# Attention weights of a quantum-style DLRM tower: 32-row VectorE multiplications replaced by selector products on TensorE

### What does this kernel compute?

```python
ar = jnp.einsum('bhnd,bhmd->bhnm', qr, kr) + jnp.einsum('bhnd,bhmd->bhnm', qi, ki)
ai = jnp.einsum('bhnd,bhmd->bhnm', qi, kr) - jnp.einsum('bhnd,bhmd->bhnm', qr, ki)
mag = jnp.sqrt(ar ** 2 + ai ** 2 + 1e-08) * HD ** (-0.5)
w = jax.nn.softmax(mag, axis=-1)
out_r = jnp.einsum('bhnm,bhmd->bhnd', w, vr)    # the same for out_i with vi
attn_r = out_r @ Wo_r.T + bo_r
...             # interference of the tokens, measurement, and a top MLP over [z, r_x]
```

### What does the change do?

The reciprocal multiplication is done in place for all 128 partitions, still token-major. A second VectorE multiplication spreads the result into `w_blocks`: for each group g, four column blocks, of which a partition of token n keeps only block n (`token_rows` is 1 there and 0 elsewhere). Four TensorE products, one for each group, with a shifted slice of a 0/1 selector (`spread`) as the stationary matrix, add up into one 128x32 tile of PSUM, and VectorE copies that to `w_att` (`take_weights`). `w_att` now holds two chunks in turn, with the head outside the token. On TensorE the four products stand at a fixed place in the order: for chunk 0 behind the values, for chunk 1 in the middle of a key product of chunk 3, for chunk 2 behind the third `turn_o` and ahead of `top_x(1)`, for chunk 3 behind `top_x(3)` and ahead of `project_out(0, (2,))`.

```diff
@@ softmax (VectorE)
-                mag_g = sm[:, 2, :].rearrange("p (g h m) -> p g h m", g=GROUPS, h=2)
-                inv_g = mx[:, :].rearrange("p (g h) -> p g h", g=GROUPS)
-                for g in range(GROUPS):
-                    for n in range(N):
-                        src, dst = slice(n * 32, n * 32 + 32), slice(g * 32, g * 32 + 32)
-                        a = c.step(dve.tensor_tensor(
-                            w_att[dst, n, :, 2 * ft:2 * ft + 2].rearrange("p m h -> p h m"), mag_g[src, g],
-                            inv_g[src, g].unsqueeze(2).broadcast_to([32, 2, N]), ALU.mult))
-                c.wait(a)
+                if ft:
+                    dve.wait_ge(S["spread_done"], ft)
+                c.wait(c.step(dve.tensor_tensor(m1, mag, mx[:, :].unsqueeze(2).broadcast_to([P, 8, N]), ALU.mult)))
+                dve.tensor_tensor(w_blocks[:, :, :, :], sm[:, 0, :].rearrange("p (g x) -> p g x", g=GROUPS).unsqueeze(2)
+                                  .broadcast_to([P, GROUPS, N, 2 * N]),
+                                  token_rows[:, :].unsqueeze(1).unsqueeze(3).broadcast_to([P, GROUPS, N, 2 * N]), ALU.mult)\
+                   .then_inc(S["blocks_ready"], 1)
+
+            def take_weights(ft):
+
+                dve.wait_ge(S["spread_done"], ft + 1)
+                a = dve.tensor_copy(w_att[:, ft % 2], spread_place(ft))
+                a.then_inc(S["w_att_taken"], 1)
+                dve.wait_ge(S["w_att_taken"], ft + 1)
@@ attend (VectorE)
-                    w = w_att[:, n, :, 2 * ft:2 * ft + 2].unsqueeze(3).broadcast_to([P, N, 2, HD])
+                    w = w_att[:, ft % 2, n].rearrange("p (h m) -> p m h", h=2).unsqueeze(3).broadcast_to([P, N, 2, HD])
@@ VectorE's order (take_weights(ft) stands ahead of attend(2 * ft) in each chunk)
             softmax(0)
             for h in range(2 * V_I + 7, 2 * V_I + 9):
                 split_lo(h // 2, (h % 2,))
+            take_weights(0)
             attend(0)
             attend(1)
...
@@ TensorE
+            def spread_weights(ft):
+
+                if ft == 0:
+                    pe.wait_ge(S["spread_made"], 1)
+                elif ft == 1:
+                    pe.wait_ge(S["w_att_taken"], 1)
+                elif ft == 3:
+                    pe.wait_ge(S["o_rest"], 5)
+                pe.wait_ge(S["blocks_ready"], ft + 1)
+                for g in range(GROUPS):
+                    mm = pe.matmul(spread_place(ft).rearrange("p n x -> p (n x)"), spread[:, 96 - 32 * g:224 - 32 * g],
+                                   w_blocks[:, g].rearrange("p n x -> p (n x)"), start=g == 0, stop=g == GROUPS - 1)
+                mm.then_inc(S["spread_done"], 1)
@@ TensorE's order
-                    query_key(ft, idx)
+                    query_key(ft, idx, 1 if (ft, idx) == (3, 1) else None)
...
+                    spread_weights(0)
             top_x(0)
             score(DT - 1)
             for t in range(3):
                 turn_o(t)
+            spread_weights(2)
             top_x(1)
             top_x(2)
             turn_o(3)
+            pe.wait_ge(S["w_att_taken"], 3)
             project_out(0, (0, 1))
             turn_o(4)
             top_x(3, (0, 1))
             turn_o(5)
             top_x(3, (2, 3))
+            spread_weights(3)
             project_out(0, (2,))
             project_out(1, (0, 1, 2), (0, 1))
             turn_o(6)
```

More of the change, by code:

```diff
@@ L160, in build_program @@
         sc = sb("scores", [P, DT, N, 2, 2, N])
-        w_att = sb("w_att", [P, N, N, H])
+        w_blocks = sb("w_blocks", [P, GROUPS, N, 2 * N])
+        w_att = sb("w_att", [P, 2, N, 2 * N])
+        token_rows = sb("token_rows", [P, N])
+        spread = sb("spread", [P, P + 3 * 32])
         sm = sb("softmax", [P, 4, 32])
@@ L242, in build_program @@
         names = """cols_loaded vecs_loaded ids_loaded bias_loaded rows_loaded gathered out_stored
-            ident_step ident_made consts sel_ready neg_made
+            ident_step ident_made spread_zeroed spread_made blocks_ready spread_done w_att_taken consts sel_ready neg_made
             x_hi_ready x_lo_ready w_hi_ready w_lo_ready w_used
@@ L281, in fill_bank, with spread_place @@
             return bank(f % 3)
+        def spread_place(ft):
+            return bank((3, 3, 4, 2)[ft])[:, 0:32].rearrange("p (n x) -> p n x", n=N)
         def turn_bank(t):
@@ L351, in _ @@
             pool.memset(eps[:, :], EPS_LN).then_inc(S["consts"], 1)
+            pool.memset(spread[:, :], 0.0).then_inc(S["spread_zeroed"], 1)
             pool.dma_start(vecs[:, :, :], vecs_in).then_inc(S["vecs_loaded"], 16)
@@ L872, in _ @@
             c.step(dve.tensor_reduce(mask[:, :], ident[:, :].rearrange("p (n b) -> p b n", b=32), AX.X, ALU.add))
+            c.step(dve.tensor_reduce(token_rows[:, :], ident[:, :].rearrange("p (n b) -> p n b", b=32), AX.X, ALU.add))
+            c.wait(c.k)
+            dve.wait_ge(S["spread_zeroed"], 1)
+            dve.tensor_copy(spread[:, 96:128], mask[:, :]).then_inc(S["spread_made"], 1)
             for u in range(V_I + 1):
@@ L903, in _ @@
             softmax(1, lambda: split_lo(SPLIT - 1, (1,)))
+            take_weights(1)
             attend(2)
@@ L907, in _ @@
             softmax(2, lambda: extract(3, (0, 1)), lambda: extract(3, (2, 3)))
+            take_weights(2)
             attend(4, (0, 1))
@@ L910, in _ @@
             softmax(3, lambda: (o_low(3), o_low(4)), lambda: o_low(5))
+            take_weights(3)
             attend(6)
@@ L1006, in values, with query_key @@
                 mm.then_inc(S["proj_done"], 1)
-            def query_key(ft, idx):
+            def query_key(ft, idx, between=None):
                 f, h = query_key_fill(ft, idx), 2 * qk_unit_of(ft) + idx // 2
@@ L1018, in query_key @@
                                        start=kt + j == 0, stop=kt == 3 and j == 2)
+                    if between is not None and kt == 1:
+                        spread_weights(between)
                 mm.then_inc(S["proj_done"], 1)
@@ L1038, in turn_o @@
                     pe.wait_ge(S["proj_free"], FILLS)
+                if t == 6:
+                    pe.wait_ge(S["w_att_taken"], 4)
                 if t >= 3:
```

### Where does the old version spend its time?

One profiled execution on the slowest core, in us unless ns is written; L12 is line 12 of the kernel. 1 busy time (PEld: TensorE's weight loads), 2 busy tenths in 40 slices (PEclk: granted clock), 3 DMA queues, 4 the chain that ended last, 5 costly groups with the idle time before them and its releaser, 6 DMA issues.

```text
span 468.6 us, 5111 instructions; the slowest of 8 cores (462.0 to 468.6 us)
## 1 busy us (share of the span) xinstructions
PE 426.7 (91%) x1938; PEld 340.8 (73%) x1938; DVE 317.4 (68%) x475; ACT 277.7 (59%) x399; POOL 23.2 (5%) x29
## 2 busy tenths in 40 slices
PE   2488989989999999999999999997979999999991
PEld 1365767867788777887688878774768888889971
DVE  2376977968995897886733697799882259548410
ACT  3365866899889997776758686751544322140430
POOL 2300000000000000000000000000000124131000
PEclk9999998999999998999999999998999999999996
DMA  7999999999999999999945022200095344210000
GB/s 189 272 335 301 348 333 343 327 342 328 329 343 339 338 323 341 339 337 336 339 162 182 0 90 91 90 1 1 10 287 196 115 156 179 92 45 1 1 0 0
DMA packets 14224, 95.85 MB, mean 205 GB/s; under 512 B 1876, under 2 KB 1892, under 8 KB 2932
## 3 DMA queue, kind: packets, MB, share of 16 engines
q1 hardware_dynamic: 13832, 94.94, 60.7%
q0 software_dynamic: 368, 0.59, 0.5%
HBM read 95.52 MB, written 0.00 MB: 204 GB/s over the span
## 4 chain that ended last, share of the span: by engine, by line
PE 40%; DMA 30%; DVE 17%; ACT 8%; issue 3%; SPq 0%; DVEq 0%; ACTq 0%
DMA raw<-w1r 11%; DMA raw<-w1i 7%; PE low_banks L1017 6%; DMA raw<-w2i 6%; DVE w_lo L659 6%; PE high_banks L1102 6%; PE high_banks L1108 6%; PE low_banks L1004 4%; DMA raw<-w_split 3%; DMA raw<-w2r 3%; PE high_banks L968 3%; PE low_banks L968 3%; ACT w_hi L379 3%; DVE att_tmp L767 2%; DVE w_att L753 2%
## 5 line engine op out<-in xcount | busy, mean ns | idle before, releaser
L659 DVE TENSOR_TENSOR w_lo<-raw,w_hi 128x1024 fp32r<-128x1024 f32 x144 | 169.6, 1220 | 60.5 <-ACT w_hi L379 60.2
L379 ACT CAST w_hi<-raw 128x1024 fp32r<-128x1024 f32 x144 | 143.3, 1047 | 45.5 <-DMA raw<-w1r 16.8
L968 PE MATMUL low_banks<-w_hi,x_hi 128*128 128x512 f32 x64 | 28.2, 441 | 20.4 <-DVE w_lo L659 20.2
L968 PE MATMUL high_banks<-w_hi,hs 128*128 128x512 f32 x128 | 42.2, 405 | 0.4 <-DVE w_lo L659 0.4
L968 PE MATMUL low_banks<-w_hi,hs 128*128 128x512 f32 x128 | 41.9, 400 | 0.5 <-DVE w_lo L659 0.5
L1017 PE MATMUL low_banks<-hs,w_hi 128*128 128x512 f32 x128 | 39.8, 392 | 0.0
L968 PEld LDWEIGHTS low_banks<-w_hi,x_hi 128*128 128x128 f32 x64 | 12.9, 201 | 29.0 <-DVE w_lo L659 15.0
L968 PEld LDWEIGHTS low_banks<-w_hi,hs 128*128 128x128 f32 x128 | 24.0, 188 | 7.9 <-DVE w_lo L659 2.4
L1102 PE MATMUL high_banks<-raw,a_re 128*128 128x256 f32 x128 | 29.0, 380 | 0.4 <-ACT a_re L494 0.4
L968 PEld LDWEIGHTS high_banks<-w_hi,hs 128*128 128x128 f32 x128 | 24.7, 193 | 6.4 <-DVE w_lo L659 0.8
L968 PE MATMUL high_banks<-w_hi,x_hi 128*128 128x512 f32 x64 | 26.8, 418 | 1.6 <-DVE w_lo L659 1.6
(11 more groups left out here) (180 smaller groups left out, 740.4 us busy)
## 6 DMA issues: line engine op xcount, KB each, us to landing
raw<-w1i SPq DMA_DIRECT2D x16, 1024.0 KB, 15.4
raw<-w2r SPq DMA_DIRECT2D x16, 1024.0 KB, 13.6
raw<-w2i SPq DMA_DIRECT2D x16, 1024.0 KB, 15.2
raw<-w_plain SPq DMA_DIRECT2D x16, 1024.0 KB, 6.0
raw<-w1r SPq DMA_DIRECT2D x15, 1024.0 KB, 16.9
raw<-w_split SPq DMA_DIRECT2D x8, 1024.0 KB, 15.7
z<-x SPq DMA_DIRECT2D x4, 256.0 KB, 16.8
raw<-w1r SPq DMA_DIRECT2D x2, 512.0 KB, 7.0
```

The lines of the kernel that those rows point to most:

```text
L379: act.copy(words(h)[0], unit_raw(u)[:, half * HALF:(half + 1) * HALF]).then_inc(S["w_hi_ready"], 1)
L659: dve.tensor_tensor(lo, unit_raw(u)[:, half * HALF:(half + 1) * HALF], hi, ALU.subtract)\
L968: mm = pe.matmul(bank(4 * e + c), x[a_][:, k, :], w[b_][:, chunk * 512:(chunk + 1) * 512], start=k + j == 0, stop=False)
```

### How fast was the old version?

| What | Before |
|---|---|
| time, median of 3 | 467.38 us |
| profiled execution, its own time | 470.45 us |
| its span, slowest core (the others 462.0 to 468.6) | 468.6 us |
| TensorE busy | 426.7 us, 91% |
| VectorE busy | 317.4 us, 68% |
| ScalarE busy | 277.7 us, 59% |
| mean granted TensorE clock, slowest core | 0.981 |
| share of VectorE's `w_att` line in the chain that ended last | 2% |

### What was predicted before the run?

TensorE sets the end, so its waits go into the time: 5.1 us of old waits gone against waits of about 0.6, 2.3, 2.1 us and 1.8 us of products, about 1 us longer: 468.3 us, range 465.0 to 471.0.

### Faster or slower?

Slower: a run takes 1.0% more time than it did.

The change makes the kernel slower by about one per cent: the ratio to the kernel before is 1.0102, with a 95% interval of 1.008 to 1.0123. In a second measurement the ratio was 1.0122 (1.0084 to 1.016). The plain median of 21 runs is 488.58 us (467.75 to 505.18), beside 466.06 us for 21 runs of the kernel before, but eleven of the 21 were disturbed executions with the cores of a die at a lower clock, which the ratios leave out, as they do three of the kernel before above 480 us; the other ten have a median of 470.9 us. The profiled execution took 472.7 us, its slowest core, core 4, 470.3 us.

The account below looks back on a forecast made before the run.

Parts of the forecast that it names:

- perhaps a lower clock behind the new gaps: TensorE behind its new waits for the softmax: the clock might drop; named in the sum with no size given.
- The sum: Whole chain: 5.1 us of old waits gone against new waits 0.6, 2.3, 2.1 us and 1.8 us products; about 1 us longer.
- Waits: TensorE waiting for softmax: about half a microsecond in chunk 0, 2.3 us chunk 2, about 2 us chunk 3; old waits gone.
- The exchange in chunks 2 and 3: TensorE, chunks 2 and 3: 3.14 us wait becomes 2.3 us plus earlier delays; chunk 3's projection ends about 346.6, not 345.66.
- The four products: TensorE, each chunk: four added products take at most 0.5 us, judged by the turns' 1.47 us for twelve.
- Chunks 0 and 1: TensorE in the first two chunks: chunk 0 loses about 1 us; chunk 1 hides its wait and costs about 0.4 us.
- VectorE's gain: VectorE, each chunk: about 3.1 us of multiplications replaced by an estimated 0.7 us; attention starts about 1.5 to 2 us earlier.
- The other way: TensorE's new waits: softmax arrives as TensorE gets there, both old waits shrink by some 2 us each; then 464 us.

### Why was the prediction wrong?

The forecast was about 1 us longer, most likely within one per cent. The direction was right; the kernel came out 1.02% slower, about 4.8 us. The step that failed is a term that the sum named only as "perhaps a lower clock behind the new gaps" and gave no price: in the first profile of the change it took 1.6 us or more from six of eight cores, and 4.9 us from two of them.

The main cause is that lower clock. In the new order TensorE stands ahead of the selector products and waits 2.52 us for the softmax in chunk 2 and 1.70 us in chunk 3. Behind these waits the granted clock fell to a mean of 0.80 over 8.65 us and 0.69 over 11.03 us on the slowest core, where core 3 of the same execution had 1.00. When idle identity products were put into the two waits and nothing else was changed, the ratio to the kernel before went from 1.0122 to 0.9994 on the same chip. The two levels, 1.2 and 2.4 GHz, can be read from one piece of work: behind the wait of chunk 3, 12 projection products took 5.26 us on the slowest core (339.68 to 344.94) at a granted 0.50, the lower level, and 2.85 us on core 3 (330.62 to 333.47) at 1.00, the upper. The Trainium skill, "TensorE: Matmul & The Clock Gate", section "Part 1: The HAM clock gate", states that a hardware monitor halves TensorE's clock by how busy the engine was of late and gives it back once it is busy; the traces here agree on the two levels, with 0.50 and 1.00 for the same products. Why it fell on some cores and not on others behind the same wait, no run here shows.

Point by point:

- The sum. Its own terms, waits of 0.6, 2.3 and 2.1 us and 1.8 us of products against 5.1 us of old waits, add up to 1.7 us and not to 1 us, before any clock.
- Waits. Forecast: about half a microsecond in chunk 0, 2.3 us in chunk 2, about 2 us in chunk 3, and the two old waits of 3.14 and 1.98 us gone. Measured: 0.60, 2.52 and 1.70 us, and neither old wait is left. This step held.
- The exchange in chunks 2 and 3. At full clock the new waits and products cost almost the same as the old waits: from the fourth score to the first interference product the kernel with its waits filled needs 0.2 us more than the one core of the kernel before that kept its clock (8.36 + 6.95 + 5.92 + 11.84 + 6.28 against 4.77 + 10.17 + 5.94 + 11.15 + 7.16 us, the 2.15 us that both have in between left out).
- The four products. Forecast: at most 0.5 us per chunk, by the turns' 0.12 us each. Measured: 0.89 us in chunk 0 (263.61 to 264.50). Each float32 product is two instructions (eight for four products) where a turn is one; the count of twelve instructions for twelve turns did not carry over. Added alone to the kernel before, with nothing waiting for them, the products cost 0.9 us over all chunks on cores that kept their clock, 0.80 of it in chunk 0, for a ratio of 1.0009. This term was mis-sized but is not the main cause.
- Chunks 0 and 1. Forecast: about 1 us and about 0.4 us. Measured: 1.65 us and 0.64 us (13.42 against 11.77, 18.35 against 17.71), mostly from the products' true length.
- VectorE's gain. Forecast: attention starts 1.5 to 2 us earlier per chunk. Measured: 1.3 us in chunk 2 and 0.8 us in chunk 3, counted from the reciprocal of the softmax to the first attention product, because VectorE now waits 1.17 and 1.70 us for TensorE.
- The clock. Left without a price. The kernel before paid it too: behind its 3.14 us wait seven of eight cores needed 7.23 to 7.57 us between two turns, and core 1 needed 5.94. On its slowest core that stretch reads (length, busy time and count of PE, PEld, DVE, ACT and POOL, then the granted clock, DMA share and GB/s):

```profile
325.13:332.36 7.23, 7.23 (x28) 5.99 (x29) 7.07 (x10) 0.69 (x1) 0.00 (x0) 0.81 0.00 0
```

- The balance of the clock. The change saves that 1.6 us. In its first profile it pays 1.7 us on five cores and 3.3 us on one in chunk 2, and 1.6 or 3.2 us on half the cores in chunk 3; in its second profile five cores paid in chunk 2 and one in chunk 3. The metric is the slowest core, and a core that comes late to this stretch and then loses its clock sets the time: in the first profile the slowest core started it last, at 251.12 us, and, with one other core, took the longest, 104.53 us, where no core of the kernel before took more than 99.55.
- What luck there was. With the waits filled, and so at full clock, the changed kernel costs the median core 0.8 us (a span of 466.0 against 465.2), near the forecast of 1 us. That is partly luck: chunks 0 and 1 cost 0.9 us more than forecast, and the lower clock behind the old wait, 1.6 us that the forecast did not know of, went away.
- The other way, both waits short and 464 us: it needs the products to stand where the softmax has already arrived. With both groups moved behind work that was there the waits did vanish, the span of the median core fell by 1.8 us, but the ratio was 1.0008, level with the kernel before and not below it.

### What carries over to other kernels?

When work moves to an engine that runs in order, price the place as well as the work: a product that waits for another engine holds back everything written behind it, and here 3.4 us of top products placed ahead of it covered the wait. A gap on TensorE can cost more than its length; in this kernel the waits of 2.5 and 1.7 us only took the place of older ones, at 0.2 us more, while the clock behind them took up to 4.9 us from a core. Compare cores of one execution piece by piece: equal work at two clocks shows the clock's price without a further run.

### What did the runs show of the hardware?

The same gap did not have the same effect on every core. Behind the 2.52 us wait six of eight cores lost 1.7 to 3.3 us in the first profile of the change and two lost nothing; behind the 1.70 us wait half the cores lost nothing and the others 1.6 or 3.2 us. In the second profile it was five cores behind the first wait and one behind the second. Waits of 0.60, 0.63, 1.09 and 1.94 us were followed by no loss. With identity products in the two gaps the granted clock stayed at 1.00 there, and no core lost anything behind them in two profiles. A tiny float32 product is not cheap: 128x32 took about 0.22 us of TensorE (0.89 us for four), near the 0.24 us of a 128x128 identity product (2.62 us for eleven), and its two weight loads took 0.19 us each.
